# Attention probabilities transposed in 32-row pieces across four heads instead of 64-row pieces across two

**Profile.** The page is one execution under the profiler, slowest core; times in us unless marked ns, Lnnn a source line. Parts: engine busy times, 40 slices in busy tenths (PEclk is TensorE's granted clock), DMA queues, the critical chain, the costliest instruction groups (busy, mean ns, idle before and its releaser), DMA issues. The chain is left out here.

```text
span 3257.2 us, 64550 instructions
## 1 busy us (share of the span) xinstructions
PE 3206.2 (98%) x24140; PEld 2688.6 (83%) x24140; DVE 1681.6 (52%) x4599; ACT 1410.5 (43%) x3885; POOL 1484.4 (46%) x1130
## 2 busy tenths in 40 slices
PE   8999999999999999999999799999999999999998
PEld 7788888888888888888888688888888888888886
DVE  4555555555555555555555454444444444444444
ACT  5666666666666666666666521111111111111111
POOL 1455555555656555555555333333333333222234
PEclk9999999999999999999999899999999999999999
DMA  3223233332333232332322421111111111111110
GB/s 130 60 75 76 76 75 76 76 82 72 76 82 76 76 77 75 78 76 73 82 73 76 119 86 52 52 52 52 52 52 52 52 52 49 29 40 44 46 52 26
DMA packets 521794, 217.68 MB, mean 67 GB/s; under 512 B 385472, under 2 KB 465344, under 8 KB 521536
## 3 DMA queue, kind: packets, MB, share of 16 engines
q1 hardware_dynamic: 521536, 214.24, 24.9%
HBM read 148.14 MB, written 66.06 MB: 66 GB/s over the span
## 5 line engine op out<-in xcount | busy, mean ns | idle before, releaser
L831 PE MATMUL proj_ps<-matrices 128*128 128x256 f32 (+1 forms) x2560 | 814.0, 318 | 8.1 <-DVE matrices L1158 4.1
L832 PE MATMUL proj_ps<-matrices 128*128 128x256 f32 (+1 forms) x2560 | 779.7, 305 | 0.0
L833 PE MATMUL proj_ps<-matrices 128*128 128x256 f32 (+1 forms) x2560 | 779.6, 305 | 0.0
L1612 ACT ACTIVATE hid<-hid_ps,b_c 128x512 f32<-128x512 f32 x256 | 176.6, 690 | 1156.5 <-PE hid_ps L1555 1156.5
L1046 ACT ACTIVATE probs<-quad_ps,neg_max 128x256 f32<-128x256 f32 x1024 | 468.7, 483 | 197.1 <-DVE neg_max L1181 197.1
L831 PEld LDWEIGHTS proj_ps<-matrices 128*128 128x128 f32 x2560 | 487.6, 190 | 74.4 <-issue 33.9
L1653 DVE CAST hid_hi<-hid 128x512 fp32r<-128x512 f32 x256 | 157.0, 613 | 721.0 <-ACT hid L1612 721.0
L833 PEld LDWEIGHTS proj_ps<-matrices 128*128 128x128 f32 x2560 | 487.9, 191 | 22.2
L832 PEld LDWEIGHTS proj_ps<-matrices 128*128 128x128 f32 x2560 | 488.4, 191 | 16.3
L1181 DVE CUSTOM_DVE_ANT_0 quad_ps<-quad_ps,mask 128x256 f32<-128x256 f32 x1024 | 397.5, 460 | 200.2 <-PE quad_ps L900 187.1
L1553 PE MATMUL hid_ps<-z_t_hi,matrices 128*128 128x512 f32 x1024 | 399.3, 390 | 6.0 <-PEq L414 5.3
(11 more groups left out here) (128 smaller groups left out, 5348.7 us busy)
## 6 DMA issues: line engine op xcount, KB each, us to landing
pe<-x SPq DMA_DIRECT2D x32, 512.0 KB, 3.5
pe_rows<-pe SPq DMA_DIRECT2D x32, 512.0 KB, 2.8
pe_again<-pe_rows SPq DMA_DIRECT2D x32, 512.0 KB, 4.0
node_rows<-rows SPq DMA_DIRECT2D x64, 256.0 KB, 2.9
z_blocks<-node_rows SPq DMA_DIRECT2D x64, 256.0 KB, 4.3
z<-node_rows SPq DMA_DIRECT2D x16, 1024.0 KB, 6.8
xr<-x SPq DMA_DIRECT2D x16, 1024.0 KB, 8.2
out<-xr SPq DMA_DIRECT2D x64, 256.0 KB, 2.0
```

Of the source, the lines that this page charges most:

```text
L831: mm(out, stat_hi, mov_hi, start=first, stop=False)
L832: mm(out, stat_hi, mov_lo, start=False, stop=False)
L833: return mm(out, stat_lo, mov_hi, start=False, stop=last)
```

**Timings so far.**

- median of 3 runs: 3259.52 us (3257.28 to 3260.59)
- the profiled execution, its own time: 3259.02 us
- its span: 3257.2 us
- PE busy: 3206.2 us (98%), 24140 matmuls and transposes
- PEld busy: 2688.6 us (83%)
- DVE busy: 1681.6 us (52%)
- ACT busy: 1410.5 us (43%)
- POOL busy: 1484.4 us (46%)
- mean granted TensorE clock: 0.994

**Reference program.**

```python
def _attn(q, k, v, mask):          # H = 8 heads, HD = 64, N = 256 rows per batch
    scores = einsum('bhid,bhjd->bhij', qh, kh) * SCALE
    scores = where(mask[:, None] > 0, scores, -inf)
    w = softmax(scores, axis=-1)
    out = einsum('bhij,bhjd->bhid', w, vh)
...
h = maximum(_layernorm(x), 0)
edge = _ln(_attn(lin(h), lin(h), lin(h), adj.T) + h)     # first attention
node = _ln(h + _attn(lin(h), lin(edge), lin(edge), adj)) # second attention
out = x + _ln(node + lin2(gelu(lin1(node))))             # feed-forward
```

**Patch.** A transpose now takes 32 rows of one head, and the four row groups of the array (rows 0 to 31, 32 to 63, 64 to 95, 96 to 127) take one head each at a time. A quad needs four turns of 16 such transposes, where it had two pairs with two turns of 8 each. Each turn after the first waits for the turn before it, because it writes to the same banks; the first turn waits for the exponentials of all four heads. The transposes of the head outputs now stand after the second and after the fourth turn. In place of two releases of two heads each, the whole quad is released to ScalarE at once.

```diff
-            def transpose_probs(h, q, own):
-                for p in (2 * q, 2 * q + 1):
-                    if own:
-                        pe_eng.wait_ge(s_first_rows, h.pos * PAIRS + p + 1)
-                    else:
-                        pe_eng.wait_ge(s_exp, h.head0 + 2 * p + 2)
-                    for j in range(NT):
-                        for t in range(NT):
-                            for a in range(2):
-                                u, half_rows = (2 * p + (a ^ own)) % QUAD, slice(a * HD, (a + 1) * HD)
-                                first = j * N + t * P + a * HD
-                                last = tr(quad_ps[u][:, first:first + HD],
-                                          probs[half_rows, u, t, j * P:(j + 1) * P], ident[half_rows, half_rows])
-                    if own:
-                        last.then_inc(s_probs_t, 2)
-                    else:
-                        last.then_inc(s_first_rows, 1)
+            def transpose_probs(h, q, turn):
+                if turn:
+                    pe_eng.wait_ge(s_some_rows, (h.pos * QUADS + q) * (QUAD - 1) + turn)
+                else:
+                    pe_eng.wait_ge(s_exp, h.head0 + (q + 1) * QUAD)
+                for j in range(NT):
+                    for t in range(NT):
+                        for u in range(QUAD):
+                            first_row = (u + turn) % QUAD * BLOCK
+                            rows_of, first = slice(first_row, first_row + BLOCK), j * N + t * P + first_row
+                            last = tr(quad_ps[u][:, first:first + BLOCK],
+                                      probs[rows_of, u, t, j * P:(j + 1) * P], ident[rows_of, rows_of])
+                if turn == QUAD - 1:
+                    last.then_inc(s_probs_t, QUAD)
+                else:
+                    last.then_inc(s_some_rows, 1)
...
-                    for own in range(2):
-                        transpose_probs(h, q, own)
-                        if q or h.before is not None:
-                            late.transpose_heads_halves(pe_eng, h if q else h.before, (2 * q - 2) % PAIRS, own)
+                    for turn in range(QUAD):
+                        transpose_probs(h, q, turn)
+                        if turn % 2 and (q or h.before is not None):
+                            late.transpose_heads_halves(pe_eng, h if q else h.before, (2 * q - 2) % PAIRS, turn // 2)
```

More of the change, by code:

```diff
@@ L509, in attention_part @@
         s_exp = sem("exp_ready")
-        s_first_rows, s_probs_t = sem("probs_first_rows_transposed"), sem("probs_transposed")
+        s_some_rows, s_probs_t = sem("probs_some_rows_transposed"), sem("probs_transposed")
         s_probs_out = sem("probs_t_ready")
```

**Outcome.** The kernel now needs 3.7% more time.

| | before | after |
|---|---|---|
| median | 3259.66 us (3257.28 to 3260.59, 4 runs) | 3380.41 us (3379.07 to 3382.14, 4 runs) |
| ratio, from all the runs and not from the two medians | 1 | 1.0372, 95% interval 1.0359 to 1.0385 |
| profiled execution, its own time | 3259.02 us | 3382.14 us |
| its span | 3257.2 us | 3380.3 us |
| PE busy | 3206.2 us (98%) | 3310.5 us (98%) |

The kernel became 120.8 us slower. The forecast was 3315 us with a range of 3268 to 3368 us. That is the right side, but the forecast step of 55 us is less than half of the size, and the measured time lies 12 us above the range.

What follows compares the result with a forecast made beforehand. The prediction took TensorE to bound the attention part. From 3259.5 us it added 77 us for drains at waits, subtracted 27 us for faster groups and added 5 us for the hand-over: about 3315 us, range 3268 to 3368 us.

Steps and rivals of the forecast that it cites:

- the forecast step of 55 us: Whole kernel: slower, from 3259.5 to about 3315 us; chance of being slower by over 0.2% put at 0.87.
- TensorE bounds the attention part, so what is added to its stream goes to the end.: Attention part: TensorE is busy 98% of the span, so added or removed TensorE time reaches the end nearly whole.
- Each turn waits for the one before it, the pipeline drains: Three waits in each quad's transposes: 0.24 + 0.24 + 0.12 = 0.60 us a quad, 77 us added in all.
- the 0.24 us: Drain at a wait between turns: about 195 ns for a 32-column transpose plus some 45 ns until the next starts.
- A group of four 32-row transposes, one in each row group, takes 49 ns: Array work in a quad's 16 groups: 13 ns less each than 62 ns, 0.21 us a quad, 27 us saved.
- The possibility that streaming is all and the kernel gets faster, 3237 us: Rival for quad transposes: 53 us saved, drains add 30, about 3237 us; faster by over 0.2% given 0.08.
- Wait for four heads and single release, 5 us.: Hand-over with ScalarE: waiting for all four heads and releasing once adds perhaps 5 us, in quads with no filler behind.

**Why the prediction had the right sign and too small a size.**

The main cause of the 120.8 us (3259.7 to 3380.4 us) is that the new order stops TensorE's stream five times in each of the 128 quads, which makes a quad 0.89 us longer, and that the finer pieces save nothing in return. Two kinds of stop share the loss: the wait of a turn (16 transposes) for the turn just before it, and the change between 32-row and 64-row transposes. With the waits between the turns made needless (each head kept in one row group; three quarters of the probabilities left out and the remaining quarter transposed four times) the kernel took 3307.7 us, 72.7 us less. With the transposes of the head outputs cut to 32 rows as well, so that 32-row and 64-row transposes no longer meet, it took 3258.6 us, another 49.1 us less and level with the kernel before (ratio 1.000, 0.999 to 1.0009). The shares depend on the order in which the two are taken out, since one wait falls where the height changes too: with the head transposes cut to 32 rows first it was 33.9 us for the heights and 87.9 us for the waits.

- *TensorE bounds the attention part, so what is added to its stream goes to the end.* Right. The time added to one quad, 0.89 us, times 128 gives 114 of the 121 us, and the feed-forward part is nearly unchanged (1416 against 1414 us).
- *Each turn waits for the one before it, the pipeline drains: 0.24 us at each of two waits, 0.12 us at the third, 0.60 us a quad, 77 us.* The mechanism was right, and 72.7 us is close to the 77 us. The two bare waits cost 0.26 us each against 0.24 us forecast. The third, counted with 0.12 us, is 0.14 us where the head transposes have 32 rows, and is hidden in the changed kernel, where the change of tile height stops the engine at the same place. That the 0.24 us came so close is partly luck: it was made of 195 ns for the last transpose and 45 ns to the next start, the latter from no row, and both were too small. The trace after has a median of 222 ns for a 32-row transpose, as for a 64-row one, and about 60 ns from the end of the last (1032.08) to the next turn (1032.14). Against that, the sum added this whole time to four full groups, although the last transpose's own place among the groups lies inside it.
- *A group of four 32-row transposes, one in each row group, takes 49 ns, halfway between 36 ns (streaming alone) and 62 ns (the load of 128 columns); 27 us saved.* This step failed. The group takes 62 ns, the upper of the two bounds, and nothing is saved. With 64 loaded columns in place of 128 the group fell to 34 ns and the changed kernel to 3319.0 us, with the number of instructions unchanged. The prediction had named both limits and had taken the middle, with nothing that spoke for it. In the kernel before, the two limits lay side by side: a pair of 64-row transposes takes 62 ns with 128 loaded columns and 54 ns with 64 (kernel 3241.0 us, 18.0 us less), so the load was the longer one. The possibility that streaming is all and the kernel gets faster, 3237 us, falls with this.
- *Wait for four heads and single release, 5 us.* Open. The kernel that has them, and has neither waits between turns nor mixed heights, took 3258.6 us, 0.4 us below the kernel before beside it (3259.0 us), but its transposes take 1.37 us a quad in place of 1.41, which is worth 5 us. So a cost of up to about 5 us can be hidden there.
- *Missing from the sum: the change of tile height.* This is the larger of the two failures: the sum had no such term, and it is 49.1 us. The transposes of the head outputs, which stand between the turns, kept 64 rows. From 32 to 64 rows the engine pauses 0.12 us, from 64 to 32 rows 0.15 us, so three pauses a quad, 0.39 us; taking them out was worth the 49.1 us. The same edit put into the kernel before, where it only cuts work (32 of 64 rows of the head outputs left out), made it 44.1 us slower. The Trainium skill, TensorEngine Tiling (Array Packing), Key Properties, says that changing the tiling mode, not just the tile, drains TensorE. The traces here agree, with 0.12 and 0.15 us. The trace of the kernel before held a hint: from the first of its four 64-row head transposes to the next load for the full array it is 0.28 us (1012.53 to 1012.81), where two pairs need 0.12.

Step by step the runs give 3259.7 - 1.1 + 49.1 + 72.7 = 3380.4 us: from the kernel before to the one without both kinds of stop (3258.6 us), and from there to the changed one. This sum comes out by construction. The independent check is the trace, where 0.89 us times 128 is 114 us; about 7 us lie outside the quads' transposes and are not explained one by one.

Whether the turns could do without their waits is not tested here: each turn writes, from another row group, to the banks of the turn before. The same page of the Trainium skill, under Gotcha 1: PSUM Pressure, says that different row tiles cannot access the same PSUM bank simultaneously. No run here shows what would happen; the kernel without the waits kept each bank to one row group instead.

**What to carry to other kernels.**

Splitting small matmuls or transposes over more row groups pays only if what is split is what holds the engine: compare the pace of a group with its streamed columns and with its loaded columns, and take the longer. Before changing the height of one kind of tile, look at what stands between its instructions: here each change of height, into a group of four small transposes and out of it, cost a pause of 0.12 to 0.15 us, as much as the four transposes themselves (0.12 us) or more. And a rotation in which every turn waits for the one just issued costs about 0.26 us a turn; in the kernel before, where eight other transposes and a group of head transposes lie between a turn and the one it waits for, no pause shows.

**What the runs showed of the hardware.**

- Groups of float32 transposes with 128 loaded columns start every 62 ns, whether the group is two tiles of 64 rows with 64 streamed columns or four of 32 rows with 32. With 64 loaded columns the steps are 54 and 34 ns. In the changed kernel twelve loads and eight matmuls are in flight at once (at 1031.75 us) in only four row groups, so they overlap even within a row group.
- Four loads and four matmuls in 34 ns is 8.5 ns a transpose, so the 15.5 ns a transpose of the changed kernel (62 ns for four) is no fixed cost of the instructions.
- The share of busy PE did not move (98% in both), though the engine stood in pauses for 0.9 us more in every quad. Starts of weight loads show such pauses; durations of matmuls hide them.
- Tiles of equal height mix without a stop, even of different lines: in the kernel without waits between turns and with head transposes of 32 rows, the head transposes run beside those of the probabilities. Timeline of PEld:

```profile
1053.11 0.14 PEld L334 LDWEIGHTS heads_ps<-ident,heads_t 32*128 32x128 f32 x1
1053.12 0.14 PEld L915 LDWEIGHTS quad_ps<-ident,probs 32*128 32x128 f32 x2
1053.12 0.19 PEld L334 LDWEIGHTS heads_ps<-ident,heads_t 32*128 32x128 f32 x2
```
